# The intra-chunk y products as two products of 64 weight columns a head, finer tap waits, and two loops written out

## What was changed

Each y product (128 weight columns) becomes two that write partitions 0 to 63 and 64 to 127 of the same bank. Each tap waits for the tap before it of its own channel tile, instead of for all three tiles. The loops of the chunk steps and of the pre-phase are written out, so all their wait values and addresses are constants, and the waits of `edge` exist in every step. Five semaphore increments that nobody waits for (`settled`) go from the step functions.

```diff
--- before.py
+++ after.py
@@ -97,25 +97,17 @@
 
 def mamba_steps(eng, step, first):
 
-    peeled, lag = 8, 6
-    for t in range(first, peeled):
+    lag = 6
+    for t in range(first, NC + lag):
         step(t, t % 2)
-    with eng.Fori(peeled // 2, NC // 2 - 1) as j:
-        for par in range(2):
-            step(2 * j + par, par)
-    for t in range(NC - 2, NC + lag):
-        step(t, t % 2)
 
 
 def pre_steps(eng, pair_step, part_step):
 
 
     pairs = NC // NB
-    for pair in range(4):
-        pair_step(pair, pair, 0)
-    with eng.Fori(1, pairs // 4 - 1) as q:
-        for r in range(4):
-            pair_step(4 * q + r, r, 0)
+    for pair in range(pairs - 4):
+        pair_step(pair, pair % 4, 0)
     part_step(0)
     for pair in range(pairs - 4, pairs):
         pair_step(pair, pair % 4, 1)
@@ -374,7 +366,6 @@
                 if on(t - 5):
 
                     wait(sp, q_x1, t - 4)
-                    settled(sp, s_sp_turns)
                     sp.dma_start(x1_rows[bass.ds(chunk_rows(t - 5, 1 - par), P), :], u_res[1 - par]
                                  ).then_inc(s_x1st[1 - par], 16)
                 if on(t + 2):
@@ -448,7 +438,6 @@
 
                     wait(pool, q_sq, c + 1)
                     wait(pool, q_r, 3 * (c - 2) + 1)
-                    settled(pool, s_pool_turns)
                     pool.tensor_scalar(rms[:, p:p + 1], ssq[:, p:p + 1], 1.0 / DI, EPS, ALU.mult, ALU.add
                                        ).then_inc(q_rms, 1)
                     wait(pool, q_rms, 2 * c + 1)
@@ -645,7 +633,9 @@
                     wait(pe, q_xdt, c + 1)
                     edge(pe, q_yv, c, 4 * (c - 1) + 2)
                     for h in range(NH):
-                        pe.matmul(bank[5][:, h * HD:(h + 1) * HD], em[p][:, h, :], xdt[p][:, h, :], start=True, stop=True)
+                        for lo in range(0, P, HD):
+                            pe.matmul(bank[5][lo:lo + HD, h * HD:(h + 1) * HD], em[p][:, h, lo:lo + HD], xdt[p][:, h, :],
+                                      start=True, stop=True)
                     wait(pe, q_s, c - 1)
                     pe.matmul(bank[6][:, :], xs[p][:, XD_TILES + 1, :], state[p].rearrange("p h d -> p (h d)"),
                               start=True, stop=True).then_inc(q_y, 1)
@@ -996,9 +986,9 @@
 
                     wait(dve, q_tap, 2 * c + n + 1)
                     for k in range(HALO):
-                        if k:
-                            wait(dve, q_conv, CONV * c + CONV // 2 * n + BANK_TILES * k)
                         for m in range(BANK_TILES * n, BANK_TILES * (n + 1)):
+                            if k:
+                                wait(dve, q_conv, CONV * c + CONV // 2 * n + BANK_TILES * (k - 1) + m % BANK_TILES + 1)
                             dve.scalar_tensor_tensor(out=cv[p][:, m, :], in0=conv_in(m, k, P),
                                                      scalar=cw_sb[:, m, k:k + 1], in1=cv[p][:, m, :], op0=ALU.mult,
                                                      op1=ALU.add).then_inc(q_conv, 1)
@@ -1057,7 +1047,6 @@
                 if on(r):
                     wait(dve, q_r, 3 * r + 2)
                     wait(dve, q_rstd, 2 * (r - 1))
-                    settled(dve, s_dve_turns)
                     dve.bn_aggr(mv[p], bst[p]).then_inc(q_r, 1)
                 if on(c):
                     wait(dve, q_yv, 4 * c + 3)
```

## The computation

```python
def _L0_attn_ref(u, in_proj_w, conv_weight, ...):
    zxbcdt = u @ in_proj_w                       # z, xBC (768 channels), dt
    conv = sum((xp[:, i:i + L, :] * cw[i] for i in range(D_CONV))) + conv_bias      # 4 taps
    xBC = conv * jax.nn.sigmoid(conv)
    ...
    Y_diag = jnp.einsum('bcln,bcsn,bhcls,bcshp->bclhp', C, B, Lmat, x)              # inside a chunk
    Y_off = jnp.einsum('bcln,bchpn,bhcl->bclhp', C, states, jnp.exp(A_cs))          # from the carried state
    y = Y + D * x
    y = y * (z * jax.nn.sigmoid(z))
    y = y * rsqrt(mean(square(y)) + EPS) * norm_weight
    return y @ out_proj_w
```

## Baseline

| what | value |
|---|---|
| median of 3 runs | 829.1 us |
| profiled execution, its own time | 829.43 us |
| profiled execution, span | 827.6 us |
| PE busy | 755.3 us (91%), 4712 matmuls |
| DVE busy | 538.3 us (65%) |
| ACT busy | 443.9 us (54%) |
| POOL busy | 416.8 us (50%) |
| L648 PE, the y products | 63.1 us, x512, mean 276 ns |
| L1002 DVE, the taps | 166.2 us, x576, mean 345 ns |
| PE and DVE busy from 200 to 300 us | 98.83 and 88.57 us |

### Profiler output for the unedited kernel

One profiled execution on the slowest core, in us unless ns is written; L12 is line 12 of the kernel. 1 busy time (PEld: TensorE's weight loads), 2 busy tenths in 40 slices (PEclk: granted clock), 3 DMA queues, 4 the chain that ended last, 5 costly groups with the idle time before them and its releaser, 6 DMA issues.

```text
span 827.6 us, 15998 instructions
## 1 busy us (share of the span) xinstructions
PE 755.3 (91%) x4712; PEld 627.6 (76%) x4712; DVE 538.3 (65%) x1418; ACT 443.9 (54%) x1065; POOL 416.8 (50%) x471
## 2 busy tenths in 40 slices
PE   6967999999999999999999843699999999999993
PEld 3555778777787877778777632599999999999993
DVE  0367999988989898898989739434444444444441
ACT  3447887877778777787777420133333333333330
POOL 0016667667576665756667413434444444444332
PEclk9979999999999999999999965599999999999997
DMA  5545610101101010000100072101101111111100
GB/s 145 180 157 185 212 34 26 40 20 38 32 25 37 20 38 27 30 32 25 38 25 20 26 280 102 39 26 39 32 31 36 40 38 39 39 34 27 39 8 1
DMA packets 35107, 46.83 MB, mean 57 GB/s; under 512 B 5133, under 2 KB 30225, under 8 KB 34930
## 3 DMA queue, kind: packets, MB, share of 16 engines
q1 hardware_dynamic: 20818, 20.12, 8.0%
q10 hardware_dynamic: 10496, 16.78, 5.8%
q0 software_dynamic: 3744, 9.31, 3.8%
HBM read 37.80 MB, written 9.31 MB: 57 GB/s over the span
## 4 chain that ended last, share of the span: by engine, by line
PE 52%; DVE 6%; issue 3%; ACTq 1%; POOL 1%; DMA 0%; DVEq 0%; ACT 0%; POOLq 0%
PE bank L755 17%; PE bank L767 16%; PE bank L626 3%; PE bank L648 3%; PE bank L595 2%; PE bank L650 2%; PE bank L686 2%; DVE arena L1002 1%; PE bank L744 1%; PE bank L636 1%; PE bank L709 1%; PE bank L665 1%; ACTq L851 1%; PE bank L577 1%; PE bank L700 1%
## 5 line engine op out<-in xcount | busy, mean ns | idle before, releaser
L1002 DVE SCALAR_TENSOR_TENSOR arena<-bank,arena 128x128 f32<-128x128 f32 x576 | 166.2, 345 | 12.3 <-ACT arena L814 6.5
L755 PE MATMUL bank<-arena 128*128 128x128 f32 x1248 | 148.0, 277 | 0.3 <-issue 0.3
L439 POOL TENSOR_TENSOR one_pass<-arena 128x1024 fp32r<-128x1024 f32 x64 | 120.1, 1898 | 50.4 <-DVE arena L989 50.4
L755 PEld LDWEIGHTS bank<-arena 128*128 128x128 f32 x1248 | 144.7, 194 | 0.7 <-issue 0.6
L767 PE MATMUL bank<-arena 128*128 x624 | 141.0, 379 | 0.0
L937 ACT ACTIVATE arena<-bank,arena 128x128 f32<-128x128 f32 x312 | 89.2, 369 | 84.8 <-PE bank L755 84.8
L767 PEld LDWEIGHTS bank<-arena 128*128 128x128 f32 x624 | 115.6, 190 | 14.1
L595 PEld LDWEIGHTS bank<-arena 128*128 128x128 f32 x768 | 93.8, 194 | 19.9 <-issue 13.9
L595 PE MATMUL bank<-arena 128*128 128x131 f32 x768 | 94.9, 280 | 4.9 <-DVE arena L1002 2.9
L1206 DVE TENSOR_TENSOR arena<-bank,arena 128x256 f32<-128x256 f32 x39 | 16.6, 425 | 117.2 <-PE bank L767 117.2
L429 POOL TENSOR_TENSOR arena<-arena 128x512 f32<-128x512 f32 x32 | 33.5, 1047 | 99.7 <-ACT arena L878 99.7
(11 more groups left out here) (168 smaller groups left out, 1287.4 us busy)
## 6 DMA issues: line engine op xcount, KB each, us to landing
arena<-in_L_ffn_W ACTq DMA_DIRECT2D x16, 1024.0 KB, 7.6
arena<-in_L_attn_u SPq DMA_DIRECT2D x64, 128.0 KB, 2.1
arena<-in_L_attn_u SPq DMA_DIRECT2D x16, 256.0 KB, 2.8
x_rows<-arena SPq DMA_DIRECT2D x32, 128.0 KB, 1.7
arena<-in_L_attn_in_proj_w SPq DMA_DIRECT2D x1, 1280.0 KB, 6.7
arena<-in_L_ffn_b SPq DMA_DIRECT2D x1, 1024.0 KB, 10.0
arena<-x_rows,arena POOLq DMA_INDIRECT x39, 3.4
out<-arena POOLq DMA_INDIRECT x39, 2.5
```

The source lines that it names most:

```text
L439: pool.tensor_tensor(ub[part], heads(values, c, P), masks[:, M_LE, :].unsqueeze(1) .broadcast_to([P, NH, P]), ALU.mult).then_inc(q_ub, 1)
L755: mm = pe.matmul(bank[(1, 6)[p] + m // 4][:, (m % 4) * P:(m % 4 + 1) * P], w1_cur[p][:, k, m * P:(m + 1) * P], xgT[p][:, k, :], start=(k = ...
L1002: dve.scalar_tensor_tensor(out=cv[p][:, m, :], in0=conv_in(m, k, P), scalar=cw_sb[:, m, k:k + 1], in1=cv[p][:, m, :], op0=ALU.mult, op1=AL ...
```

## On the chip

New time over old: 0.966, so faster.

The changed kernel takes 801.1 us (median of 4 runs, 800.58 to 802.56) against 829.5 us (829.06 to 830.06); the ratio is 0.966 with a 95% interval of 0.9644 to 0.9677. That is 28.3 us less.

The account below looks back on a forecast made before the run. The prediction took TensorE to bound the chunk steps, with a VectorE chain just beside it. From 829.1 us it took 6.8 (loop), 1 (tap waits) and 1 (pre-phase), y products near zero: 820.3, rounded to 820 us, range 803 to 829.

Parts of the forecast that it names:

- The way (faster): Whole kernel: predicted direction of the measured time, with chances faster 0.80, same 0.06, slower 0.14.
- What bounds the chunk steps: Chunk steps: TensorE bounds, matmuls nearly back to back; a VectorE chain just beside holds L577 back by 0.17 us.
- The loop written out: Chunk-step loop: registers delay VectorE's chain, 0.31 us idle a step before L577; over 22 steps -6.8 us.
- The finer tap waits: VectorE's taps in the chunk steps: they shorten the same chain; once the loop is gone, perhaps -1 us.
- The pre-phase written out: Pre-phase loop: may give another -1 us, an estimate without a row of its own.
- The y products: Chunk steps: the uncertain term, two cases weighed about evenly, +7 us or -17 us, taken as near zero.
- the second case: Y products: array halves load or stream beside each other, 0.08 us a pair, -0.5 us a step, -17 us in all.
- The first case: Y products: weight loads set the pace, 32 instructions at 0.064 us take 2.05 us against 1.83, +7 us over 32 steps.
- The forecast's favourable case: Y products: array halves beside each other, 0.08 us a pair, -17 us in all; weighed about evenly with the +7 us case.
- the forecast's 135 ns for 64: Y products: load of 64 weight columns, by proportion from 91 ns for 8 and 185 ns for 128.

## Afterwards

### Why the prediction was wrong

The main cause of the measured 28.3 us is the split of the y products. With the split alone the kernel took 812.5 us against 830.7, 18.2 us less; with the loops alone written out it took 820.2 us, 10.5 us less. The two add up to the whole within the spread. The way (faster) was forecast, but as 820 us with a range down to 803 us, and it came to 801.1: the gain was three times the forecast one.

- **What bounds the chunk steps: right for the written-out steps, in part for the loop.** It was said that TensorE's products are nearly back to back, with a VectorE chain just beside them. After the change PE is busy 100.00 of the 100 us from 200 to 300 us. In the loop the chain was not only beside them: it begins behind the y products and held the transposes back, so that they started 2.05 us after the line ahead instead of 1.72. The y products lay on the path all the same: with the split alone a loop step went from 13.04 to 12.42 us.
- **The loop written out, forecast at -6.8 us: right in its mechanism, a little small.** It was read from the trace before that loop steps took 13.04 us and written-out ones 12.73, all else equal. With only the loops written out a middle step took 12.69 us and the kernel 10.5 us less (7.6 to 11.9 by its interval). VectorE's way from the product behind the y products to its first tap shrank from 5.82 to 5.53 us. A comparison within one trace was a good guide.
- **The finer tap waits, forecast at -1 us once the loop is gone: right within what can be measured.** Put back to the old form in the changed kernel the step grew from 12.07 to 12.09 us, and the time was 803.3 us, with intervals that overlap. Alone in the loop kernel the finer waits gave 7.0 us. They and the written-out loop recover the same idle time in front of the transposes: added up, the three parts done alone would be 35.7 us, 7 more than was measured.
- **The pre-phase written out, forecast at -1 us: wrong.** Its dt products take the same time before and after, 27.10 us from its fourth group of transposes on.
- **The y products, forecast as a term near zero: this is the step that failed.** Two cases were weighed about evenly, one in which 32 instructions cost +7 us and one in which the halves run beside each other, -17 us. Their mean is -5 us and not zero, so the sum should have come to about 815 us; and the second case is what happened, a little stronger. The first case is what happens when neighbours are in the same half: with the same half products ordered lower half first, then upper half, 32 instructions took 1.83 us, and the kernel 825.8 us, 5.6 us more than with whole products, the old tap waits and written-out loops. In turns, as the change writes them, they took 1.08 us, 0.068 us a pair on average where one full product had taken 0.113. The forecast's favourable case had 0.08 us a pair and, with the other terms, gave the 803 us at which the range ended. A mean of two outcomes that exclude each other is no likeliest case. (The pace of whole products, given as 0.114 us, is right, but it is the 1.81 us to the next line's start over 16, and not the 1.98 us that cover their ends.)
- **The cost at the seams was not forecast.** The products' own stretch shrinks by 1.81 - 1.08 = 0.73 us, but the instruction ahead of it now starts 0.44 us before it instead of 0.36, and the one behind takes 0.96 us to the next line instead of 0.92. Net it is 0.61 us a step; 12.69 - 12.07 = 0.62 is measured between the kernel with the old y products and tap waits and the changed one, 20 us over 32 steps.

The signs were in the trace of before. Sixteen products with 128 weight columns and 64 moving columns started 0.113 us apart, although the stream of 64 columns takes only 0.054 (512 columns: 0.43 us). And products with twice as many moving columns were no slower:

```profile
325.23 2.84 PE L595 MATMUL bank<-arena 128*128 128x131 f32 x24
327.82 1.18 PE L665 MATMUL bank<-one_pass 128*128 128x512 f32 x4
```

Those 24 take 327.82 - 325.23 = 2.59 us, 0.108 each. The y products were thus held back by something other than their stream, and half of the time could go if that something could run beside itself. A weight load's recorded duration is 192 ns with 128 columns, 138 with 64 and 110 with 32; the forecast's 135 ns for 64 was close. The Trainium skill, "TensorE: Matmul & The Clock Gate", section "LDWEIGHTS (loading the stationary operand)", puts a weight load at P / 1.2 ns for P columns, by which estimates are 107 ns for 128 and 53 for 64; the traces agree in the differences, 54 ns from 64 to 128 columns and 28 from 32 to 64. By that rule, with loads one after the other, the split would have changed nothing. The Trainium skill, "TensorEngine Tiling (Array Packing)", section "Theoretical Speedup", gives up to 2x where the small dimension is at most 64 and up to 4x where it is at most 32; here, once running, a pair in two halves came every 0.058 us and a whole product every 0.113, 1.9 times as fast, and a group of four quarters took 0.058 us too, no faster still.

Streams of different halves do overlap: at the time per column of the long products two streams of 64 columns in turn would take 2 x 0.054 = 0.108 us, and a pair takes 0.058. Left open is how the weight loads do it. Their recorded durations differ by 54 ns from 64 to 128 columns; if that is what 64 columns cost, two loads in turn would take 108 ns, more than the 58 measured for a pair, which speaks for the loads overlapping too. No run isolated it.

### What to carry to other kernels

A product with few moving columns and 128 weight columns can be limited by something other than its stream, as here: compare the distance between its starts with the time per column of a long product. Where it is clearly above, try to cut the weight columns in two and write the two halves directly behind each other, in turns; grouped by half, the same instructions gained nothing here. And where a kernel has both written-out and looped steps of the same work, the trace already holds the price of the loop; look also for whether a cheaper edit on the chain that the loop delays recovers the same time. Here the finer tap waits alone gave 7.0 us of it.

### What the runs showed of the hardware

- Two f32 products of 128x64 weights and 64 moving columns each, in different halves of the array's columns, start within 0.01 us, and the next pair comes 0.058 us later (0.11 behind the first pair); in the same half they start 0.057 us apart, 0.114 us for two. Whole products of 128x128 weights start 0.113 us apart.
- In four parts, four start within 0.04 us, and the next group of four comes 0.058 us later.
- Going from full-width products to half-width ones and back cost 0.12 us in all (0.08 ahead, 0.04 behind); ahead of the quarters the same 0.43 us stand between the last full-width line and the first narrow one.
- A wait of a VectorE instruction for one three places back, in place of a wait for the one right ahead, takes 0.13 us from each of the two places in a group of nine taps (2.67 to 2.41 us).
- The same chunk step took 13.04 us in a hardware loop with wait values in registers and 12.69 us written out; 0.3 us of that lies on VectorE, between the product behind the y products and the first tap (5.82 and 5.53 us).
